# A two-step top-p graph layer on one core: five regroupings of its search, its flags and its sums

### Which function is being tuned?

```python
h = relu(layernorm(x))
S = adj + eye;  R = S / S.sum(axis=1, keepdims=True)
Z, Xf, Xa = 0, h, h
for s in range(2):
    logits = (Xa @ W1) @ W2 @ (Xa @ W3).T
    order = argsort(-logits, axis=1)
    probs = softmax(sorted logits);  k = sum(cumsum(probs) < 0.9) + 1
    A = softmax(logits, with -inf outside the first k of order)
    Xf, Xa = R @ Xf, A @ Xa
    Z = Z + Xf @ U1[s] + Xa @ U2[s]
out = x + layernorm(h + Z) * gamma + beta
```

### Which lines change?

- Phase 0: lo_of_P runs three tiles behind h instead of two.
- Step 0: five light passes instead of four.
- Step 1: the first five levels of the eight are done on ScalarE instead of four, so VectorE does three.
- Step 1: the sum of Z of tile i - 1 is split into pieces between the seven logits chunks of tile i + 2.
- Tie scan: the number of equal values comes from the comparison's own sum, and the flags are made and gathered ahead of the scan; the read of the flag and the branch stand behind the scan.
- Between the steps: the keys of the first 3072 columns and the first six logits chunks of tile 0 come before the last tile's rows are finished.

```diff
@@ -31,8 +31,8 @@
     assert NG == NCH and NG % 2 == 1
     FS, RSC = 2.0 ** 10, 2.0 ** 14
     P_TOP, EPS = 0.9, 1e-5
-    PASSES = (4, 8)
-    LEVELS = 4
+    PASSES = (5, 8)
+    LEVELS = 5
     WIN, PARTS = 32, 8
     RING = 4
     ALL_PASSES = 27
@@ -227,6 +227,8 @@
 
 
         PERIOD = 2 * NG
+        KEYS = (NCH - 1) * CHUNK
+        assert KEYS <= (T - 1) * P
         assert PERIOD % 2 == 0 and 2 * PERIOD % RING == 0 and NG + 4 <= PERIOD
 
         def group(i, par, m):
@@ -294,9 +296,9 @@
             tiles(sp, phase0)
             store_q0(T - 1, 1)
 
-            def load_k(s):
+            def load_k(s, a, b):
                 for rows, part, K in ((0, 0, K12), (DA, 1, K12), (0, 0, K13), (DA, 2, K13)):
-                    sp.dma_start(K[rows:rows + DA, :], k_dram[s, :, part, :]).then_inc(k_in, 16)
+                    sp.dma_start(K[rows:rows + DA, a:b], k_dram[s, :, part, a:b]).then_inc(k_in, 16)
 
             def load_q(s, i, par):
                 sp.dma_start(qs[par][:, :, :].rearrange("r a c -> r (a c)"),
@@ -317,7 +319,7 @@
 
             for par in range(2):
                 sp.wait_ge(qk_stored[par], 64 * (PAIRS + 1))
-            load_k(0)
+            load_k(0, 0, NP)
             load_q(0, 0, 0)
             load_q(0, 1, 1)
             sp.wait_ge(q0_made, T)
@@ -374,13 +376,17 @@
                 sp.dma_start(RT, rt_dram[bass.ds(r, 1), :, :, :].rearrange("o p b c -> (o p) b c")).then_inc(rt_in, 16)
 
             load_RT(0)
+
+            sp.wait_ge(qk_stored[0], 64 * (PAIRS + T))
+            sp.wait_ge(logits_made, T * NCH)
+            load_k(1, 0, KEYS)
+            load_q(1, 0, 0)
+            load_q(1, 1, 1)
             sp.wait_ge(used, group(T - 1, 1, NG)[0] + RING)
             sp.wait_ge(b_stored, 16 * T)
             rows_of_step0(T - 1)
             sp.wait_ge(qk_stored[0], 64 * (PAIRS + 1 + T))
-            load_k(1)
-            load_q(1, 0, 0)
-            load_q(1, 1, 1)
+            load_k(1, KEYS, NP)
             sp.wait_ge(b_stored, 16 * (T + 1))
             for half in range(2):
                 a, b = half * T // 2, (half + 1) * T // 2
@@ -811,8 +817,8 @@
                 nc.vector.tensor_scalar(XN[par][:, :], xi, 0.0, FS, ALU.max, ALU.mult).then_inc(h_made, 1)
                 if is_tile(i, 1):
                     norms_of_U()
-                if late:
-                    lo_of_P(i - 2, par)
+                if not isinstance(i, int) or i >= 3:
+                    lo_of_P(i - 3, 1 - par)
 
             def adj_recip_of(i):
 
@@ -829,7 +835,9 @@
             phase0(0, 0, 0)
             phase0(1, 0, 1)
             dve.wait_ge(x_in[1], 16)
-            with dve.Fori(1, J1) as j:
+            phase0(2, 1, 0)
+            phase0(3, 1, 1)
+            with dve.Fori(2, J1) as j:
                 phase0(j * 2, j, 0)
                 phase0(j * 2 + 1, j, 1)
             dve.wait_ge(x_in[2], 32)
@@ -839,6 +847,7 @@
             phase0(T - 2, PAIRS - 1, 0)
             phase0(T - 1, PAIRS - 1, 1)
             adj_recip_of(0)
+            lo_of_P(T - 3, 1)
             lo_of_P(T - 2, 0)
             lo_of_P(T - 1, 1)
             nc.vector.reciprocal(inv_e, e)
@@ -959,20 +968,21 @@
 
 
                 c, n = col, count[:, 0:N]
-                nc.vector.tensor_scalar(n, E[par][:, 0:N], c["v_star"], None, ALU.is_equal)
-                dve.drain()
+                nc.vector.tensor_scalar(n, E[par][:, 0:N], c["v_star"], 0.0, ALU.is_equal, ALU.add, accum_out=c["tmp"])
+                dve.drain()
+                nc.vector.scalar_tensor_tensor(out=c["reach"], in0=c["tmp"], scalar=c["v_star"], in1=c["mass_gt"],
+                                               op0=ALU.mult, op1=ALU.add)
+                nc.vector.tensor_scalar(c["tmp2"], c["mass_gt"], 1 - SLACK, c["goal"], ALU.mult, ALU.is_ge)
+                dve.drain()
+                nc.vector.tensor_scalar(c["tmp"], c["reach"], 1 + SLACK, c["goal"], ALU.mult, ALU.is_lt)
+                dve.drain()
+                nc.vector.tensor_tensor(flags[:, 0:1], c["tmp"], c["tmp2"], ALU.max)
+                dve.drain()
+                gather_flags()
+
                 nc.vector.tensor_tensor_scan(n, n, n, 0.0, ALU.add, ALU.max)
-                dve.drain()
-                nc.vector.scalar_tensor_tensor(out=c["reach"], in0=count[:, N - 1:N], scalar=c["v_star"], in1=c["mass_gt"],
-                                               op0=ALU.mult, op1=ALU.add)
-                dve.drain()
-                nc.vector.tensor_scalar(c["tmp"], c["reach"], 1 + SLACK, c["goal"], ALU.mult, ALU.is_lt)
-                nc.vector.tensor_scalar(c["tmp2"], c["mass_gt"], 1 - SLACK, c["goal"], ALU.mult, ALU.is_ge)
-                dve.drain()
-                nc.vector.tensor_tensor(flags[:, 0:1], c["tmp"], c["tmp2"], ALU.max)
-                dve.drain()
-
-            def any_flag():
+
+            def gather_flags():
 
                 c = col
                 nc.vector.transpose(flagsT[:, :], flags[:, :])
@@ -984,6 +994,9 @@
                 dve.drain()
                 nc.vector.tensor_reduce(flag_i[0:1, :], w_win[0:1, 0:4], AX.X, ALU.max)
                 dve.drain()
+
+            def any_flag():
+
                 return dve.value_load(flag_i[0:1, 0:1], min_val=0, max_val=1)
 
             def peel(par):
@@ -1127,6 +1142,7 @@
                     add_G(i - 1)
                     lo_of_B(i - 1)
                     add_T(i, par)
+                    take_chunks(1, 0, 0, range(NCH - 1))
                     add_G(i)
                     lo_of_B(i)
 
@@ -1134,28 +1150,44 @@
 
 
             nc.vector.memset(EM[:, N:NP], 0.0)
-            take_logits(1, 0, 0)
+            take_chunks(1, 0, 0, (NCH - 1,))
+            max_of_chunks(1, 0)
             take_logits(1, 1, 1)
             search(1, 0, 0, lambda k: None)
 
-            def sum_Z(i, j, par):
+            def sum_Z(i, j, par, take):
+
                 z = zt[par]
+                take((0, 1))
                 dve.wait_ge(z1_in[par], 16 * (j + 1))
                 dve.wait_ge(R_done, i + 1)
                 nc.vector.scalar_tensor_tensor(out=z[:, :], in0=acc_R[par], scalar=from_R, in1=z[:, :], op0=ALU.mult, op1=ALU.add)
+                take((2,))
                 dve.drain()
                 dve.wait_ge(A_done, i + 1)
                 nc.vector.scalar_tensor_tensor(out=z[:, :], in0=acc_A[par], scalar=from_A[par], in1=z[:, :], op0=ALU.mult,
                                                op1=ALU.add)
-                dve.drain()
-                mean_and_variance(z[:, :], y_moments[par])
-                dve.sem_inc(z_summed, 1)
+                take((3,))
+                dve.drain()
+                nc.vector.bn_stats(st6, z[:, :])
+                take((4,))
+                dve.drain()
+                nc.vector.bn_aggr(y_moments[par], st6)
+                take((5,))
+                dve.drain().then_inc(z_summed, 1)
+                take((6,))
 
             def step1(i, j, par):
+                def take(c):
+                    if has(i, 2):
+                        take_chunks(1, i + 2, par, c)
+
+                if is_tile(i, 0):
+                    take(range(NCH))
+                else:
+                    sum_Z(i - 1, j if par else j - 1, 1 - par, take)
                 if has(i, 2):
-                    take_logits(1, i + 2, par)
-                if not is_tile(i, 0):
-                    sum_Z(i - 1, j if par else j - 1, 1 - par)
+                    max_of_chunks(1, par)
 
                 def between(k):
                     if k == "threshold":
@@ -1165,7 +1197,7 @@
                     search(1, i + 1, 1 - par, between, LEVELS)
 
             tiles(dve, step1)
-            sum_Z(T - 1, PAIRS - 1, 1)
+            sum_Z(T - 1, PAIRS - 1, 1, lambda c: None)
 
         @block.tensor
         def _(pe):
@@ -1325,6 +1357,8 @@
                     if m == 12:
                         times_U2_1(i)
                 if not has(i, 1):
+                    pe.wait_ge(k_in, 128)
+                    logits(1, 0, 0, 0, range(NCH - 1))
                     turn_Xa(i)
                     times_U2_0(i)
                     query_W2(T + i)
@@ -1350,8 +1384,8 @@
             tiles(pe, step0)
 
 
-            pe.wait_ge(k_in, 128)
-            logits(1, 0, 0, 0)
+            pe.wait_ge(k_in, 192)
+            chunks(1, 0, 0, (NCH - 1,))
             logits(1, 1, 0, 1)
             pe.wait_ge(xb_in, 32)
             pe.wait_ge(t_added, T)
```

More of the change, by code:

```diff
@@ L961, in count_equals @@
                 c, n = col, count[:, 0:N]
-                nc.vector.tensor_scalar(n, E[par][:, 0:N], c["v_star"], None, ALU.is_equal)
+                nc.vector.tensor_scalar(n, E[par][:, 0:N], c["v_star"], 0.0, ALU.is_equal, ALU.add, accum_out=c["tmp"])
                 dve.drain()
-                nc.vector.tensor_tensor_scan(n, n, n, 0.0, ALU.add, ALU.max)
-                dve.drain()
-                nc.vector.scalar_tensor_tensor(out=c["reach"], in0=count[:, N - 1:N], scalar=c["v_star"], in1=c["mass_gt"],
```

(7 more changed lines are left out.)

### What does the profiler show before the change?

The page is one execution under the profiler, slowest core; times in us unless marked ns, Lnnn a source line. Parts: engine busy times, 40 slices in busy tenths (PEclk is TensorE's granted clock), DMA queues, the critical chain, the costliest instruction groups (busy, mean ns, idle before and its releaser), DMA issues.

```text
span 4012.0 us, 46278 instructions
## 1 busy us (share of the span) xinstructions
PE 2957.4 (74%) x13289; PEld 1482.4 (37%) x13340; DVE 2720.6 (68%) x5321; ACT 1887.8 (47%) x3016; POOL 797.5 (20%) x761
## 2 busy tenths in 40 slices
PE   4666589969999999999475457667575665757656
PEld 2333245534555555555232223233232332323322
DVE  2111477787777777777338887878787787887884
ACT  2222344434454445444225546556465564656640
POOL 1111000000000000000000224334242342423333
PEclk7888899989999999999788778888787887888877
DMA  4111312222222222222161000100101010010100
GB/s 149 40 40 40 101 62 92 75 72 68 94 94 92 70 94 93 93 72 91 46 210 43 27 27 27 52 26 29 50 26 52 26 46 33 26 52 26 46 31 16
DMA packets 116952, 245.86 MB, mean 61 GB/s; under 512 B 26868, under 2 KB 43508, under 8 KB 110065
## 3 DMA queue, kind: packets, MB, share of 16 engines
q1 hardware_dynamic: 116720, 243.76, 18.1%
HBM read 150.85 MB, written 92.86 MB: 61 GB/s over the span
## 4 chain that ended last, share of the span: by engine, by line
DVE 41%; PE 36%; issue 9%; DVEq 5%; ACT 3%; DMA 2%; another core or an unknown queue 1%; POOLq 1%; SPq 1%; POOL 0%; ACTq 0%
DVE masked L874 10%; DVE masked L901 5%; DVE masked L964 5%; PE pT L1244 5%; DVE cols L907 4%; PE pR L1259 3%; PE pR L1261 3%; PE pR L1260 3%; PE pL L1231 3%; PE pZ L1185 3%; PE pT L1185 3%; DVE masked L1043 2%; DVE U L1045 2%; PE pX L1185 2%; PE pT L1251 1%
## 5 line engine op out<-in xcount | busy, mean ns | idle before, releaser
L874 DVE SCALAR_TENSOR_TENSOR masked<-E,cols 128x3327 bf16<-128x3327 f32 x212 | 781.0, 3684 | 12.9 <-issue 0.4
L1244 PE MATMUL pT<-ident,U 128*128 128x128 f32 x676 | 142.6, 344 | 645.5 <-DVE cols L1085 585.1
L627 ACT ACTIVATE ring<-pT 128x512 f16<-128x512 f32 (+1 forms) x364 | 206.0, 566 | 781.9 <-PE pT L1244 716.7
L723 ACT ACTIVATE ring<-pT 128x512 f16<-128x512 f32 x104 | 62.1, 597 | 691.2 <-PE pT L1244 691.2
L854 DVE TENSOR_SCALAR_CACHE_REDUCE E<-pL 128x512 f32<-128x512 f32 (+1 forms) x364 | 230.2, 652 | 221.0 <-PE pL L1231 187.5
L1244 PEld LDWEIGHTS pT<-ident,U 128*128 128x128 f32 x676 | 97.0, 174 | 726.7 <-issue 512.1
L1231 PE MATMUL pL<-K,qs 128*128 128x512 bf16 (+1 forms) x1041 | 281.7, 398 | 85.3 <-DVE E L854 46.4
L1259 PE MATMUL pA<-XA,ring 128*128 128x512 f16 x884 | 339.8, 384 | 0.0
L1260 PE MATMUL pA<-XA,ring 128*128 128x512 f16 x884 | 339.2, 384 | 0.0
L1261 PE MATMUL pA<-XA,ring 128*128 128x512 f16 x884 | 338.4, 383 | 0.0
L707 ACT ACTIVATE unread<-E,more_cols 128x3327 uint8<-128x3327 f32 x100 | 307.1, 3071 | 6.9
(11 more groups left out here) (269 smaller groups left out, 6210.9 us busy)
## 6 DMA issues: line engine op xcount, KB each, us to landing
AD<-rt_dram SPq DMA_DIRECT2D x26, 1664.0 KB, 7.0
AD<-in_adj_dram SPq DMA_DIRECT2D x25, 1663.5 KB
rt_dram<-ring SPq DMA_DIRECT2D x156, 256.0 KB, 2.0
zt<-h_plus_z SPq DMA_DIRECT2D x39, 256.0 KB, 2.7
h_plus_z<-XN SPq DMA_DIRECT2D x26, 256.0 KB, 2.2
q_dram<-E SPq DMA_DIRECT2D x26, 256.0 KB, 2.2
unread<-q_dram SPq DMA_DIRECT2D x26, 256.0 KB, 2.7
t_next<-XN SPq DMA_DIRECT2D x26, 256.0 KB, 2.1
```

The source lines that it names most:

```text
L874: nc.vector.scalar_tensor_tensor(out=choice[:, 0:N], in0=E[par][:, 0:N], scalar=c["t"], in1=E[par][:, 0:N], op0=ALU.is_gt, op1=ALU.mult, a ...
L1244: last = nc.tensor.matmul(pT[bank][:, b % GB, :], src[:, b * P:(b + 1) * P], ident[:, :], is_transpose=True, start=(b % GB == 0), stop=Fal ...
```

### How fast was the old version?

| | |
|---|---|
| time, median of 3 (lowest to highest) | 4015.6 us (4015.14 to 4015.91) |
| profiled execution, its span | 4013.8 us, 4012.0 us |
| busy: TensorE, VectorE, ScalarE, GpSimd | 2957.4, 2720.6, 1887.8, 797.5 us |
| chain that ended last: VectorE, TensorE, issue | 41%, 36%, 9% |
| light passes and full passes, line 874 | 212 x 3684 ns |
| tie scan, line 964 | 30 x 7122 ns, two of them between 540 and 1960 us |
| ScalarE levels, lines 705 and 707 | 100 x 3056 ns, 100 x 3071 ns |
| logits chunks on VectorE, line 854: idle time before them | 221.0 us, of it 187.5 us ended by TensorE |

### What was expected?

Each stage was given its own limit: TensorE's waits in phase 0 and step 0, VectorE in step 1. Terms of -105, +103, -35, -185 and -8 us sum to -230 us: 3785 us, between 3700 and 3865 us.

### Faster or slower?

Change in run time: -5.1%.

The changed kernel takes 3808.9 us (median of 4, 3807.5 to 3813.9) where the kernel before takes 4015.8 us: a ratio of 0.9485, 95% interval 0.9469 to 0.9501. The forecast was 3785 us, in a range of 3700 to 3865 us.

What follows compares the result with a forecast made beforehand.

Steps and rivals of the forecast that it cites:

- Phase 0, forecast -105 us: Phase 0: VectorE's 5.1 us wait leaves the chain, TensorE still waits about 0.7 us; 4.4 us in 24 tiles, -105 us.
- The fifth pass in step 0, forecast +103 us: Step 0: the pass stands exposed between adjacency sum and window; 4.3 us with two small operations, 24 tiles, +103 us.
- -35 us for a flagged tile: Step 0: the narrower start of the search should spare the one flagged tile inside the step, -35 us.
- The earlier keys, forecast -8 us: Between the steps: loading keys of step 1 earlier gives -8 us.
- Step 1, forecast -185 us: Step 1, bound by VectorE at about 69 us a tile: together -7.4 us in 25 tiles, -185 us.
- The pass moved to ScalarE: Step 1: one pass goes from VectorE to ScalarE, -4.3 us a tile.
- The flags: Step 1: flag read and branch, 3.52 us, hide under the scan, 2.3 us counted; comparison with a sum costs +1.7 us.
- The sum of Z: Step 1: the sum fits into idle time between the logits chunks, -2.5 us a tile.
- The fear that ScalarE with five levels becomes the limit of step 1: Part of the strongest slower case: five levels, 31 us of passes a tile, eat step 1's gain; about 4075 us, slower 0.04.

### Why was the prediction right?

The kernel became 5.15% faster, from 4015.8 to 3808.9 us, because two stages became shorter by more than the other two became longer. Step 1, bound by VectorE, shrank by 191 us, and phase 0, where TensorE waited for VectorE, by 144 us. Step 0 grew by 113 us and the passage between the steps by 17 us. The forecast had the sign of three of the four stages and a sum that is 24 us too favourable. That it came so close is partly luck: errors of 39 us in phase 0, 45 us in step 0 and 25 us between the steps cancel in part.

**Phase 0, forecast -105 us: right in mechanism, too small.** The step was: VectorE waits for the upper half of h.U1_1 before it makes the next h, so TensorE idles 5.1 us a tile; put one tile later, the wait leaves the chain. The trace after shows a gap of 0.6 us, and with that one operation put back two tiles behind, the kernel took 3959.1 us, 150 us more. The term counted only the idle time, and that was sized rightly: 4.5 us a tile went. With it gone the granted clock from 180 to 260 us rose from 0.82 to 1.00, and the transposes and query products behind the gap fell from 2.8 us to 1.5 us a tile; a tile as a whole fell from 16.4 to 9.6 us.

**The fifth pass in step 0, forecast +103 us and -35 us for a flagged tile: right in mechanism, too small.** A tile's period, from one search window to the next, went from 56.7 us to 62.6 us (means of 17 and 21 tiles), 5.8 us more instead of the 4.3 us of the pass. With four passes the kernel took 3692.2 us, so the pass costs 116.7 us net of the flagged tile, whose search stayed open and took the tie scan too; it does spare that one (28 tie scans instead of 30; that tile had taken 96.7 us, 40 us more than another, where the forecast had 35 us). The wrong step was to price the pass by its own length. The delay makes TensorE wait 5.0 us before the logits instead of 0.8 us, and the 15 logits products behind that wait take 5.1 us in the mean instead of 3.6 us, since the granted clock falls there (0.70 in the tile read, 1.00 before): 4.2 and 1.6 us, together the 5.8 us. Part of this is order: with the adjacency reciprocal taken behind the fifth pass instead of before it, the kernel took 3760.9 us, 48 us less, and the logits ran at 1.00. I had expected nothing from that. Against four passes the fifth then costs 4.3 us a tile and 68.7 us in all, the sizes that the forecast gave it (4.3 us, and 103 - 35 = 68 us): in this loop its own length was the price where TensorE's wait came in shorter pieces, and not where it came as one of 5 us.

The pass itself took 4.66 us (4.57 us of them in the chain) instead of 3.69 us, beside a GpSimd subtraction of 1.15 us that began at 583.77 us; before the change the same subtraction ran beside the window, whose first read then took 2.70 us instead of 1.95 us. The Trainium skill says in "SBUF — State Buffer", section "SBUF: two separate sides", that a VectorE operation with two SBUF inputs and a GpSimd operation that reads SBUF need the same pair of ports, that the one that starts first holds it for its whole length, and that the other waits. This trace agrees that the two hold each other up, by 0.75 to 0.97 us beside a GpSimd operation of 1.15 us; it does not show that the first one wins, for the pass that lost is recorded as starting 0.02 us before the subtraction. The conflict was there before and only changed its victim: 18 passes of step 0 took over 4 us where none did, and the window's first reads fell from a mean of 2.59 to 1.95 us.

**The earlier keys, forecast -8 us: wrong.** They cost time, since with keys and first logits late again the kernel took 3794.7 us, 14.2 us less. The step took the keys' landing (8.4 us) off the chain and put nothing in. But the early load stands on the queue behind 8.3 MB of other loads (two of 3328 KB and one of 1664 KB), which kept the DMA engines 96% busy until it was in; its landing took 18.6 us, and TensorE was told to make the logits of those keys before it turns the last rows of step 0. That transpose came 59 us after the last mask instead of 28 us; what is saved later, a landing of 2.2 us instead of 8.4 us and six logits chunks, is less.

**Step 1, forecast -185 us: right as a sum, measured -191 us.** The pass moved to ScalarE was priced right (4.3 us in 25 tiles, 107 us): with four levels the kernel took 115.7 us more, 112 us of it in step 1. The flags were priced far too low: the forecast netted about 15 us (2.3 us hidden, 1.7 us paid, 25 tiles), and with the old order the kernel took 54.2 us more. All of the read and the branch hides under the 7.09 us scan, and they had taken 3.3 us a call before (93.1 us in 28 calls), not 2.3 us. The sum of Z was priced at 62 us. It was not run alone, so its worth stays open: the two runs leave about 25 us of the 191 us for it, and the rows say more.

Read from the rows of step 1, in means of a tile, the passes fell from 17.4 to 13.2 us, the stretch from the comparison to the first operation behind the branch from 16.0 to 14.5 us, and the stretch of logits and sum from 15.3 to 11.9 us. Two stretches grew: from the window to the comparison from 13.2 to 14.0 us, and from the branch to the end of the mask from 10.0 to 10.5 us. Together that is 7.9 us, as the period fell (71.1 to 63.2 us); the forecast's 7.4 us came out right because the stretches of the flags and of the sum fell by about 1 us more each and a loss of 1.3 us was not foreseen. The reads of E that the window makes, two in a tile, grew from a mean of 1951 to 2333 ns, all of it in the second (1951 to 2714 ns). In the changed kernel the slow ones stand beside GpSimd's work on the output rows:

```profile
2712.23 1.95 DVE L910 SCALAR_TENSOR_TENSOR masked<-E,cols 128x1664 f32<-128x1664 f32 x1
...
2716.41 2.88 DVE L910 SCALAR_TENSOR_TENSOR masked<-E,cols 128x1663 f32<-128x1663 f32 x1
```
```profile
2716.28 1.27 POOL L511 TENSOR_TENSOR U<-U,w 128x512 f32<-128x512 f32 x1
```

That these 0.8 us a tile, about 20 us in the stage, come from GpSimd and offset a part of the gain is argued from these rows and not shown by a run. The fear that ScalarE with five levels becomes the limit of step 1 did not come true: the pass came off in full.

### What carries over to other kernels?

Price an operation that is put into, or taken out of, a loop between two engines by what the waiting engine does next, not by its length alone: where it idled in one piece of 5 us in this loop, its clock fell and its next products paid too, and moving one wait behind the new operation gave back 48 of 117 us. A load that is issued early is early only if its queue is free then and no consumer is moved ahead of work on the chain for it. A read of a flag and a branch cost next to nothing here (0.8 us in 27 calls) once a long operation that does not depend on the branch was issued just ahead of them.

### What did the runs show of the hardware?

- Reading a flag and branching on VectorE took 1.4 to 6.7 us (3.4 us in the mean of 27 calls) with nothing ahead of it, and left 0.8 us of idle time in 27 calls when a 7.09 us scan was issued before it.
- After waits of 5.0 us in each tile of step 0, with TensorE otherwise busy, the granted clock of the next stretch was 0.70 in the tile read, and the 15 products there took 5.1 us in the mean instead of 3.6 us; with the wait cut to 0.6 us or less it was 0.99 from 420 to 1782 us.
- The same comparison over 128 x 3327 values took 1.96 us without and 3.68 us with a sum of its results.
